# TensorE's program of one tile brought to 768 instructions, in a kernel of two attention stages

### What does this kernel compute?

```python
# first stage: x is (1, 2048, 128); 16 heads of 8, causal over all 2048 rows
x = x + layernorm(attention(layernorm(x)))
# second stage: six layers, 16 heads of 64, windows of 32 rows with one window of look-back
for i in range(6):
    q, k, v = split(shift_tokens(x) @ Wqkv[i], 3)        # 128 -> 3 x 1024
    q, k = rotary(l2norm(q) * q_scale[i]), rotary(l2norm(k) * k_scale[i])
    p = softmax(mask(q @ k_of_this_and_the_last_window.T * 8))
    x = (p @ v) @ Wo[i] + x                              # 1024 -> 128
    xn = layernorm(shift_tokens(x))
    a, gate = split(xn @ W1[i] + b1[i], 2)               # 128 -> 2 x 341
    x = (a * gelu(gate)) @ W2[i] + b2[i] + x
out = x0 + layernorm(x)
```

### Which lines change?

Each step of the second stage gets more TensorE instructions. The projections of q and k are made in matmuls of 128 columns in place of 512 (16 products a tile for 4). The projection of the values is made in 256 columns in place of 512 (8 products for 4), but one of its two halves keeps 512 in a tile that starts a rotary phase. A helper `idle` puts waits on a semaphore that has long been reached: 4 of them in every step, 8 where a tile of the kind just named is at hand, 82 once at the second stage's start, and 148 once near the end of the first stage.

```diff
+        def idle(pe, n):
+
+            for _ in range(2 * n):
+                pe.wait_ge(identb_ready, 1)
+
...
                 elif what == "xT":
                     c = i[0]
+                    if c == NQC - 1:
+                        idle(pe, 74)
                     pe.wait_ge(x_norm, 4 * c + 4)
...
                 def project(s, b):
 
-                    return mm(bank[:, 2 * s + b, :], resid[:, own], wqk[:, 1024 * s + 512 * b:1024 * s + 512 * b + 512],
-                              start=True, stop=True)
+                    for i in range(4):
+                        o = 1024 * s + 512 * b + P * i
+                        last = mm(bank[:, 2 * s + b, P * i:P * i + P], resid[:, own], wqk[:, o:o + P], start=True, stop=True)
+                    return last
...
-                    for odd in range(2):
-                        last = mm(bank[DH * odd:DH * odd + DH, 7, :], keys, wv2[:, :, odd, :], start=True, stop=True)
+                    parts = 1 if m == 0 and turned_back(t) else 2
+                    for i in range(parts):
+                        k, c = 8 // parts, QC // parts
+                        for odd in range(2):
+                            last = mm(bank[DH * odd:DH * odd + DH, 7, c * i:c * i + c], keys, wv2[:, k * i:k * i + k, odd, :],
+                                      start=True, stop=True)
                     last.then_inc(v_proj, 1)
...
                     project(1, 0)
                     project(1, 1).then_inc(k_proj, 1)
+                if on(n, 2):
+                    idle(pe, (2 if n > 2 else 41) + 2 * turned_back(t))
                 if on(n, 3):
```

### What did one profiled run look like?

The page is one execution under the profiler, slowest core; times in us unless marked ns, Lnnn a source line. Parts: engine busy times, 40 slices in busy tenths (PEclk is TensorE's granted clock), DMA queues, the critical chain, the costliest instruction groups (busy, mean ns, idle before and its releaser), DMA issues.

```text
span 2434.8 us, 85303 instructions
## 1 busy us (share of the span) xinstructions
PE 2199.1 (90%) x36499; PEld 1431.9 (59%) x36564; DVE 2048.3 (84%) x2725; ACT 1701.5 (70%) x3482; POOL 1012.4 (42%) x562
## 2 busy tenths in 40 slices
PE   3689999997599999999999999999999999999994
PEld 2233333332367776777667766777767767677673
DVE  7588777775688998998988998898988988898994
ACT  1245667675378787777777777777777778787783
POOL 2500101000455455455455455555455455455450
PEclk8699999999799999999999999999999999999997
DMA  4400303001011112111211112111121111211110
GB/s 121 61 1 3 41 2 41 2 9 37 18 31 33 32 50 57 30 33 33 55 48 32 32 32 55 50 30 33 31 66 40 31 32 42 61 35 33 29 33 23
DMA packets 69751, 88.81 MB, mean 36 GB/s; under 512 B 23102, under 2 KB 38524, under 8 KB 69356
## 3 DMA queue, kind: packets, MB, share of 16 engines
q1 hardware_dynamic: 63238, 73.44, 11.8%
q0 software_dynamic: 5056, 8.73, 2.8%
q10 hardware_dynamic: 1080, 1.18, 0.3%
HBM read 28.56 MB, written 4.39 MB: 14 GB/s over the span
## 4 chain that ended last, share of the span: by engine, by line
PE 29%; issue 27%; POOL 22%; DVE 16%; ACT 5%; DMA 1%; POOLq 0%; ACTq 0%; DVEq 0%; SPq 0%
POOL arena L702 16%; POOL arena L708 6%; PE bank L967 5%; PE bank L927 4%; PE bank L949 4%; DVE arena L1378 3%; PE bank L1033 3%; PE bank L1027 3%; DVE arena L1257 3%; PE bank L1048 2%; ACT arena L809 1%; PE bank L1042 1%; PE bank L1055 1%; DVE arena L1438 1%; ACT arena L756 1%
## 5 line engine op out<-in xcount | busy, mean ns | idle before, releaser
L702 POOL TENSOR_TENSOR arena<-arena 128x1024 f32<-128x1024 f32 x192 | 539.3, 2809 | 186.0 <-ACT arena L784 183.8
L756 ACT ACTIVATE arena<-bank 128x512 f32<-128x512 f32 (+3 forms) x640 | 317.7, 551 | 219.2 <-PE bank L949 107.3
L1033 PEld LDWEIGHTS bank<-ident,arena 128*128 128x128 f32 x3072 | 337.8, 141 | 188.9 <-issue 116.1
L719 POOL TENSOR_TENSOR arena<-arena 128x1024 f32<-128x1024 f32 x96 | 182.3, 1899 | 627.9 <-ACT arena L784 627.9
L1033 PE MATMUL bank<-ident,arena 128*128 128x128 f32 x3072 | 423.3, 279 | 16.6 <-DVE arena L1391 8.2
L809 ACT ACTIVATE arena<-bank 128x512 f32<-128x512 f32 x768 | 414.4, 602 | 29.5 <-PE bank L1033 26.5
L1257 DVE TENSOR_REDUCE arena<-bank 128x1 f32<-128x1024 f32 (+7 forms) x384 | 335.5, 908 | 96.6 <-PE bank L930 51.3
L784 ACT ACTIVATE arena<-bank 128x1024 f32<-128x1024 f32 x192 | 195.3, 1017 | 293.3 <-PE bank L1027 292.4
L1027 PE MATMUL bank<-wqk,arena 128*128 128x512 f32 x768 | 376.6, 614 | 2.3 <-DVE arena L1349 2.1
L1378 DVE TENSOR_REDUCE arena<-arena 128x16 f32<-128x1024 f32 x192 | 233.4, 1216 | 151.7 <-POOL arena L708 146.5
L1371 DVE TENSOR_TENSOR arena<-bank,arena 128x1024 f32<-128x1024 f32 x192 | 234.0, 1219 | 8.0 <-ACT arena L784 5.1
(11 more groups left out here) (154 smaller groups left out, 3431.6 us busy)
## 6 DMA issues: line engine op xcount, KB each, us to landing
arena<-arena SPq DMA_DIRECT2D x768, 64.0 KB, 2.0
arena<-qk_parts POOLq DMA_DIRECT2D x54, 128.0 KB, 9.3
wqk<-in_L_ffn_Wqkv SPq DMA_DIRECT2D x12, 512.0 KB, 3.6
qk_parts<-arena SPq DMA_DIRECT2D x24, 128.0 KB, 2.9
wv<-in_L_ffn_Wqkv SPq DMA_DIRECT2D x6, 512.0 KB, 4.1
wo<-in_L_ffn_Wo SPq DMA_DIRECT2D x6, 512.0 KB, 3.9
w<-in_L_ffn_W SPq DMA_DIRECT2D x6, 341.0 KB, 2.9
out<-x SPq DMA_DIRECT2D x1, 1024.0 KB, 5.1
```

The costliest lines, as they stand in the source:

```text
L702: gp.tensor_tensor(rots[:, s], raw_qk[:, s], tab(l, t, s, 1).to_broadcast([P, H, DH]), ALU.mult).then_inc(done, 1)
L756: act.activation(ring[:, u % 8, lo:QC], bank[:, 4 + u % 3, lo:QC], ACT.Exp, scale=SCALE1).then_inc(exp_done, 1)
L1033: last = pe.transpose(bank[:, out + b, P * (i % 4):P * (i % 4) + P], src[:, i].rearrange("p h d -> p (h d)"), ident[:, :])
```

### What were the times without the change?

| what | value |
|---|---|
| median of 3 runs | 2437.41 us (2432.37 to 2439.87) |
| the profiled execution: its own time, its span | 2436.63 us, 2434.8 us |
| granted clock of TensorE, mean | 0.97 |
| 1400 to 1800 us: TensorE busy, clock | 382.48 of 400 us, 1.00 |
| 1400 to 1800 us: VectorE, ScalarE, GpSimd busy | 357.84, 310.98, 214.16 of 400 us |
| chain that ended last, by engine | PE 29%, issue 27%, POOL 22%, DVE 16%, ACT 5% |

### Did it help?

New time over old: 0.9935, so faster.

The kernel took 2418.76 us (median of 5 runs, 2415.70 to 2421.14) for 2432.37 us before (5 runs on the same chip): the ratio is 0.9935, with a 95% interval of 0.9915 to 0.9955. It is faster by 13.6 us, where 45 us were forecast.

The account below looks back on a forecast made before the run. The prediction took TensorE to bound the second stage. Stalls -54, delays behind them -8, split +12 and waits +5 summed to -45 us, so 2392 us, within 2348 to 2455.

Parts of the forecast that it names:

- Step 1: TensorE's dense runs in the second stage: program fetched in blocks of 256 instructions, so TensorE stands still, once for 1.83 us.
- Step 2: Second stage's two dense runs: 65 stalls over 96 tiles lose 54 us, all regained where fixed block edges miss the runs.
- further 8 us: Projection behind a stall in the second stage: delay, read from 3.07 us against 1.72, goes too, gaining 8 us.
- Step 3: Projections in the second stage: splitting 512 columns into 128 costs 0.12 us a tile, 12 us in all; values charged nothing.
- 5 us for the waits of the steady tiles: Four added waits a tile on TensorE: 12 us at most, taken as 5 since they can pass during long matmuls.
- Step 4: Second stage: TensorE sets the pace, its matmuls busy for 90% of the span, VectorE next with 84%.
- The rival: Fixed edges fall on a dense run's edges: every tile stalls about 1.4 us, 134 us for 54; slower in all 0.23.

### Why the direction was right and the size wrong

**The main cause.** The stalls of TensorE did go, but with them gone TensorE did not set the pace. A ring did, a chain of waits through four engines that comes back to its start one tile later, 17.97 us a lap: TensorE's own program became 0.65 us a tile shorter, and only 0.27 were gained. In the ring, GpSimd makes two passes over q, a product with the sine table and a square. When these were put in the other order, which shortens the ring and leaves TensorE's program as it is, the kernel after the change fell from 2418.76 to 2368.39 us, and the kernel before it only from 2433.73 to 2413.59: there the change gained 45.2 us, for 13.6 us here. That 45 was also the forecast is luck, as its terms were others.

**Step 1, what the stalls are.** I read them as the fetch of TensorE's program in blocks of 256 instructions, which a dense run of 256 short instructions outpaces. The runs bear it out. In the trace before, TensorE's program arrives in a packet every 7 us (median, 690 to 2380 us), and all 62 halts of over 0.3 us for which the profile names no releaser end 1.2 to 1.6 us after such a packet has landed (from 690 us on). After the change no wait of the dense runs is left; with the same split and no padding the edges wander again, and the time is that of the kernel before (ratio 1.0003, 0.9994 to 1.0012). With the edges a quarter of a block later, on the kernel with the other order of passes, the run of the scores alone grew from 1.414 to 2.171 us a tile, and 2368.39 us became 2439.87. The Trainium skill, page "Runtime: NRT & Kernel Launch", section "Instruction fetch mechanics", states blocks of 16 KiB or 256 instructions, and the packets agree: 5.14 MB in 314. It also says that the cost of crossing a block is mostly hidden; here it came to 0.78 us a tile, and the measurement decides.

**Step 2, the size of the stalls.** 54 us from the waits named "issue" was too little. By the starts of TensorE's groups the two runs fell from 1.919 + 1.728 to 1.454 + 1.415 us, 0.78 a tile or 75 us in all. The wait rows count only part of such a gap. The forecast's further 8 us, for delays behind a stall, had no sound ground: the projection that took 3.07 us was that of k, and the 1.72 us it was held against was that of q. The same chain has the projection of k behind runs without a stall:

```profile
1526.62 2.04 PE bank L1027 x4
...
1545.13 1.91 PE bank L1027 x4
```

**Step 3, the price.** Forecast were 0.12 us a tile for the split; the projections went from 3.578 to 3.710, so 0.13. For the values nothing was charged, and their two projections took 1.02 us each before and after. The 5 us for the waits of the steady tiles don't show in any row. The price of the split was right.

**Step 4, "TensorE sets the pace".** This step failed. I took it from busy shares, 90% for TensorE and 84% for VectorE, and from 60 us of the chain that happened to run over TensorE; over 700 to 2380 us of the same trace, GpSimd's two lines for its passes over q (the sine line serves k too) made 30% of the chain and TensorE's lines 17%. Nor would the chain have settled it: with the other order of passes, where TensorE is busy for 399.5 of 400 us, it still names GpSimd for a third of the time and "issue" for 60%. The timeline of the kernel after shows one lap of the ring (start, length, engine, what; idle time before it):

```profile
1488.99 1.22 DVE L1456 TENSOR_TENSOR arena<-bank,arena 128x1024 f32<-128x1024 f32 x1
...
1490.25 1.06 ACT L855 ACTIVATE arena<-arena 128x1024 f32<-128x1024 f32 x1 [1.03 <-DVE arena L1456]
...
1491.36 1.09 PE L1042 MATMUL bank<-ident,arena 128*128 128x128 f32 x8
...
1492.29 1.95 PE L1036 MATMUL bank<-wqk,arena 128*128 128x128 f32 x16
1492.32 1.59 ACT L814 ACTIVATE arena<-bank 128x512 f32<-128x512 f32 x3
...
1494.59 1.01 ACT L789 ACTIVATE arena<-bank 128x1024 f32<-128x1024 f32 x1
...
1495.58 1.18 DVE L1406 TENSOR_TENSOR arena<-arena 128x1024 f32<-128x1024 f32 x1
1495.68 3.31 POOL L707 TENSOR_TENSOR arena<-arena 128x1024 f32<-128x1024 f32 x1 [2.15 <-ACT arena L789]
...
1498.95 1.89 POOL L713 TENSOR_TENSOR arena<-arena 128x1024 f32<-128x1024 f32 x1
...
1500.88 1.22 DVE L1393 TENSOR_REDUCE arena<-arena 128x16 f32<-128x1024 f32 x1 [1.59 <-POOL arena L713]
...
1502.01 1.22 DVE L1400 TENSOR_TENSOR arena<-arena 128x1024 f32<-128x1024 f32 x1
...
1506.95 1.22 DVE L1456 TENSOR_TENSOR arena<-bank,arena 128x1024 f32<-128x1024 f32 x1
```

VectorE subtracts the row maxima (L1456); ScalarE takes the exponential; TensorE turns the probabilities and projects the next q; ScalarE empties those banks and copies q (L789); GpSimd multiplies it by the sine table (L707) and squares it (L713); VectorE, idle for 1.59 us until then, sums the squares (L1393), works through its list and comes to the next subtraction 17.96 us after the last. TensorE's part of a lap is the transposes and the projection of q; the run of probabilities times values lies outside it. One extra GpSimd product in this ring made a tile 0.82 us longer (17.94 to 18.76), though GpSimd is busy for only 54% of the time.

The steady tiles go in fours: 17.97, 18.79, 17.16 and 17.97 us, whose mean is 17.97. The 17.16 follows the tile of 18.79 and shows how fast TensorE could go when it had fallen behind the ring. That before the change its stalls filled this gap of some 0.8 us is argued from these sums; no run shows it by itself. Of the 0.78 us a tile that the stalls gave free, 0.13 went to the split and 0.30 to new waits for VectorE at the transposes and the centring product. That leaves 0.35 on the tiles that don't start a rotary phase; over all tiles the period fell by 0.27 us, 26 us over 95 tiles.

**Step 5, what the forecast left out.** The steady part began 10.8 us later in the profile after, at 686.3 us for 675.4. 3.1 us of it are a pause behind the 82 waits at the second stage's start; I had taken those once-only waits as free. 5.2 us were there already when the second stage began, and that moment lay anywhere between 624.7 and 630.6 us in the twelve profiles of this study, so some of it is chance. The three kernels without the waits near the end of the first stage lay at 625.3 to 625.9 us and eight of the nine with them at 627.4 to 630.6, so those waits may have cost some of it; the ninth, at 624.7, keeps this open. The rest, 2.5 us, stays open. -26 + 11 = -15 us is the difference of the two profiled spans, 2434.8 and 2419.3 us.

**The rival** (the fixed edges fall on a dense run, every tile stalls, 2535 us) did not come about, but its mechanism is real: with the edges a quarter and half a block later, the kernel with the other order of passes took about 70 us more.

### What carries over to other kernels?

A wait that is taken off a busy engine is worth what is left after the next ring: before summing up stalls, look in every engine's waits for one that recurs in each tile (here VectorE on GpSimd, 1.5 us before the change), add up one lap from the timeline, and take the longer of lap and engine. A busy share near 100% on TensorE doesn't tell which it is; making one suspect longer by a known amount does, and shortening the ring showed the rest. Where an unrolled program has runs of very short instructions, the place of the block edges against them is worth tuning, with work that is needed anyway as padding, and it must be tuned again after any edit of that engine's list.

### What did the runs show of the hardware that was not expected?

- Two consecutive waits on a semaphore became one instruction of TensorE's program: where 64 waits a tile stood in for the 64 instructions of the split, the program came in 302 packets for 314, 32 instructions a tile short. Waits that were long fulfilled are not free: 41 such instructions made a pause of 3.1 us, and some 24 behind each pair of projections made 1.2 and 0.8 us a tile.
- GpSimd's first pass over q is the slow one, whichever it is: the sine pass took 3.31 us as the first and 2.38 us as the second, the square 2.79 us in the mean as the first and 1.90 as the second. In the lap above the sine pass starts at 1495.68 us, just after VectorE's normalising product began at 1495.58 for 1.18 us, and is 0.93 us longer. The Trainium skill, page "SBUF — State Buffer", section "SBUF: two separate sides", states that VectorE with two SBUF inputs and GpSimd hold one port pair exclusively, the loser waiting for the whole instruction; the lap above agrees with it, as 0.93 us is nearly the 1.08 us that were left of VectorE's product.
- The other way round it seems to hold too: with the square first, VectorE's rotary addition took 1348 ns in the mean for 1215. In one lap it took 1.55 us from 1492.43 us on, beside a GpSimd product that ran for 0.61 us from 1492.29.
